# Reordering the last chunk's second layer in a fused two-layer recurrent kernel

### What does this kernel compute?

```python
xn = layernorm(x)                       # x: output of layer 0
diffs = xn[1:] - xn[:-1]                # differences of neighbours
mag = norm(diffs); normed = diffs / mag
w = pos_weights * tanh(2 * mag)         # over a window of the last 8 differences
sims = normed @ guidance.T / norms      # 512 guidance vectors: "dots"
g_weights = softmax(2 * sims)
influence = g_weights @ guidance
traj = sum_window((0.6*normed + 0.4*influence) * w) / max(sum_window(w), 1e-8)
gate = silu(xn @ (w_ternary * scale).T) # "f1"
out = x + traj * gate
```

### What was edited?

In the tail the differences of a tile are made as soon as it is transposed; the four gate products and their activations come in a block, each gate into a buffer of its own (in space that is free by then); the four similarity products follow in a block, each in a bank of its own (4, 5, 2, 3), and the four exponentials with them. The weighted sums alternate between banks 6-7 and 0-1, and VectorE does the last addition directly behind the product, where GpSimd did it. Exponentials and the two window matrices get three buffers instead of two, in all chunks. The layer-1 reciprocal root is worked for two tiles at once instead of for each, also in all chunks.

```diff
@@ GpSimd
-        def ln1_rstd(c, j):
-            e.wait_ge(q["bn1_d"], 4 * c + j + 1)
-            fence(e.tensor_scalar(pv_[:, 0:1], mv1[:, j, 1:2], 1e-5, None, ALU.add))
-            rsqrt(rstd1[:, j:j + 1], pv_[:, 0:1], 1, "r1_p")
+        def ln1_rstd(c, p):
+            e.wait_ge(q["bn1_d"], 4 * c + 2 * p + 2)
+            fence(e.tensor_scalar(pv_[:, 0:2], mv1[:, 2 * p:2 * p + 2, 1], 1e-5, None, ALU.add))
+            rsqrt(rstd1[:, 2 * p:2 * p + 2], pv_[:, 0:2], 2, "r1_p")
...
-                        for j in range(NT):
-                            ln1_rstd(c - 1, j)
+                        ln1_rstd(c - 1, 0)
+                        ln1_rstd(c - 1, 1)
...
-        for j in range(NT):
-            ln1_rstd(NCH - 1, j)
+        ln1_rstd(NCH - 1, 0)
+        ln1_rstd(NCH - 1, 1)
         window_stats(NCH - 1)
-        for i in range(NT):
-            last_add(NCH - 1, i)
@@ TensorE, tail
                 for j in range(NT):
-                    x1_flip(c - 1, j)
-                f1(c - 1, 0, 0)
-                for j in range(NT):
-                    e_flip(c - 1, j)
-                f1(c - 1, 1, 2)
+                    x1_flip(L, j)
+                e_flip(L, 0)
+                e_flip(L, 1)
+                f1(L, 0, 0)
+                e_flip(L, 2)
+                e_flip(L, 3)
+                f1(L, 1, 2)
+                f1(L, 2, 6)
+                f1(L, 3, 0)
...
                 den(L)
-                dots(L, 0)
-                dots(L, 1)
-                gws(L, 0)
-                num(L, 0, True)
-                f1(L, 2, 0)
-                dots(L, 2)
-                gws(L, 1)
-                num(L, 1, True)
-                f1(L, 3, 2)
-                dots(L, 3)
-                gws(L, 2)
-                num(L, 2, True)
-                gws(L, 3)
-                num(L, 3, True)
+                for i in range(NT):
+                    dots(L, i, DOT_BANKS[i])
+                gws(L, 0, DOT_BANKS[0])
+                for i in range(NT):
+                    if i + 1 < NT:
+                        gws(L, i + 1, DOT_BANKS[i + 1])
+                    num(L, i, NUM_BANKS[i])
@@ VectorE
+        def last_trajectory(c, i):
...
+            e.scalar_tensor_tensor(last_tg[i], _r(o, "p a b -> p (a b)"), rden[:, i:i + 1], last_g1[i],
+                                   ALU.mult, ALU.mult).then_inc(q["tg_d"], 1)
+            e.wait_ge(q["tg_d"], t + 1)
+            e.tensor_tensor(last_tg[i], last_tg[i], xtile(c, i), ALU.add).then_inc(q["x2_d"], 1)
...
+                diffs(L, 0)
                 ln1_apply(L, 2)
+                diffs(L, 1)
                 ln1_apply(L, 3)
-                for j in range(NT):
-                    diffs(L, j)
-                for j in range(NT):
-                    dif_evict(L, j)
+                diffs(L, 2)
+                dif_evict(L, 0)
+                diffs(L, 3)
+                dif_evict(L, 1)
+                dif_evict(L, 2)
+                dif_evict(L, 3)
...
                 window_matrix(L, 0)
+                window_matrix(L, 1)
                 window_sum(L)
+                softmax_matrix(L, 0)
+                softmax_matrix(L, 1)
+                gw_evict(L, 0, DOT_BANKS[0])
+                softmax_matrix(L, 2)
                 for i in range(NT):
-                    softmax_matrix(L, i)
-                    gw_evict(L, i)
                     if i + 1 < NT:
-                        window_matrix(L, i + 1)
-                    trajectory(L, i)
+                        gw_evict(L, i + 1, DOT_BANKS[i + 1])
+                    if i + 2 < NT:
+                        window_matrix(L, i + 2)
+                    last_trajectory(L, i)
+                    if i == 0:
+                        softmax_matrix(L, 3)
@@ ScalarE, tail
-                for j in range(NT):
-                    square(L, j)
+                square(L, 0)
+                square(L, 1)
+                last_gate1(L, 0, 0)
+                square(L, 2)
+                square(L, 3)
+                last_gate1(L, 1, 2)
                 weights(L)
...
-                gate1(L, 0, 0)
-                softmax_exp(L, 0)
-                softmax_exp(L, 1)
-                gate1(L, 1, 2)
-                softmax_exp(L, 2)
-                gate1(L, 2, 0)
-                softmax_exp(L, 3)
-                gate1(L, 3, 2)
+                last_gate1(L, 2, 6)
+                last_gate1(L, 3, 0)
+                for i in range(NT):
+                    softmax_exp(L, i, DOT_BANKS[i])
```

More of the change, by code:

```diff
@@ L99, in build_fused @@
     dif = sbt("dif", [128, 5, D], BF16)
-    exps = [sbt("exp%d" % i, [128, G], BF16) for i in range(2)]
+    exps = [sbt("exp%d" % i, [128, G], BF16) for i in range(3)]
     gwT = sbt("gwT", [128, GB, 128], BF16)
@@ L109, in build_fused @@
     mfirst = sbt("mfirst_s", [128, 128], F32)
-    onesb = sbt("onesb", [128, 128], F32)
-    mc = [sbt("mc%d" % i, [128, 160], BF16) for i in range(2)]
-    mg = [sbt("mg%d" % i, [128, 256], BF16) for i in range(2)]
+    mc = [sbt("mc%d" % i, [128, 160], BF16) for i in range(3)]
+    mg = [sbt("mg%d" % i, [128, 256], BF16) for i in range(3)]
     tdc = sbt("tdc", [128, DB], F32)
@@ L133, in build_fused @@
     rden = sbt("rden", [128, NT], F32)
-    sume = sbt("sume", [128, 2], F32)
-    rsum = sbt("rsum", [128, 2], F32)
+    sume = sbt("sume", [128, 3], F32)
+    rsum = sbt("rsum", [128, 3], F32)
     gn2 = sbt("gn2", [128, GB], F32)
@@ L155, in build_fused @@
              "gnrm_d", "asum_d", "scl_d", "wp_d", "wl_d",
-             "ppre", "pstep", "r0_p", "r1_p", "mag_p", "st_p", "x2_p", "ginv_p"]
+             "ppre", "pstep", "r0_p", "r1_p", "mag_p", "st_p", "x2_p", "ginv_p", "x2_d"]
     q = {n: es.enter_context(nc.semaphore(n)) for n in names}
@@ L215, in wait_consumed @@
             e.wait_ge(q["du_mm"], 4 * c + (u - 20 if u < 24 else u - 22))
+    DOT_BANKS = (4, 5, 2, 3)
+    NUM_BANKS = (6, 0, 6, 0)
+    last_g1 = [_r(h_sb[:, 2 * i:2 * i + 2, :], "p a t -> p (a t)") for i in range(NT)]
+    onesb = _r(gwT[:], "p g t -> p (g t)").bitcast(F32)[:, 0:128]
+    xn0_flat = _r(xn0T[:], "p b t -> p (b t)").bitcast(F32)
+    last_tg = [tg[0][:], tg[1][:], xn0_flat[:, 0:D], xn0_flat[:, D:2 * D]]
     def xtile(c, j):
@@ L245, in sp @@
             load_x(0, j)
-        for dst, src in ((tdc[:], td_c), (tfc[:], tf_c), (mcat[:], mcat_d), (mfirst[:], mfirst_d), (onesb[:], ones_d)):
+        for dst, src in ((tdc[:], td_c), (tfc[:], tf_c), (mcat[:], mcat_d), (mfirst[:], mfirst_d), (onesb, ones_d)):
             e.dma_start(out=dst, in_=src).then_inc(q["consts"], 16)
@@ L274, in sp @@
         for i in range(NT):
-            store(4 * (NCH - 1) + i)
+            t = 4 * (NCH - 1) + i
+            e.wait_ge(q["x2_d"], i + 1)
+            e.dma_start(out=out_d[t * 128:(t + 1) * 128, :], in_=last_tg[i]).then_inc(st[t % 2], 16)
         for b in range(2):
@@ L434, in den, with dots @@
             m.then_inc(q["den_mm"], 1)
-        def dots(c, i):
-            if i == 0:
+        def dots(c, i, bank):
+            if c == NCH - 1 and i >= 2:
+                e.wait_ge(q["g1_a"], 4 * c + 2)
+            elif i == 0:
                 e.wait_ge(q["dif_ev"], 4 * c + 4)
@@ L443, in dots @@
             for b in range(DB):
-                m = e.matmul(ps[:, 4 + i % 2, :], eT[:, b, i * 128:(i + 1) * 128], guid_nT[:, b, :],
+                m = e.matmul(ps[:, bank, :], eT[:, b, i * 128:(i + 1) * 128], guid_nT[:, b, :],
                              start=(b == 0), stop=(b == DB - 1))
@@ L449, in f1 @@
             t = 4 * c + i
-            if bank == 6:
+            if c == NCH - 1:
+                if i == 3:
+                    e.wait_ge(q["g1_a"], 4 * c + 1)
+            else:
                 if i > 0:
@@ L455, in f1 @@
                     e.wait_ge(q["kv_d"], 8 * (c + 1) + 7)
-            elif i >= 2:
-                e.wait_ge(q["g1_a"], t - 1)
             if c == 0 and i == 0:
@@ L465, in f1, with gws @@
             m.then_inc(q["f1_mm"], 1)
-        def gws(c, i):
+        def gws(c, i, bank):
             t = 4 * c + i
@@ L471, in gws, with num @@
             for gi in range(GB):
-                o = ps[:, 4 + i % 2, gi * 128:(gi + 1) * 128]
-                m = e.matmul(o, exps[t % 2][:, gi * 128:(gi + 1) * 128], mg[t % 2][:, 0:128],
+                o = ps[:, bank, gi * 128:(gi + 1) * 128]
+                m = e.matmul(o, exps[t % 3][:, gi * 128:(gi + 1) * 128], mg[t % 3][:, 0:128],
                              start=True, stop=(t == 0))
                 if t > 0:
-                    m = e.matmul(o, exps[1 - t % 2][:, gi * 128:(gi + 1) * 128],
-                                 mg[1 - t % 2][:, 128:256], start=False, stop=True)
+                    m = e.matmul(o, exps[(t - 1) % 3][:, gi * 128:(gi + 1) * 128],
+                                 mg[(t - 1) % 3][:, 128:256], start=False, stop=True)
             m.then_inc(q["gw_mm"], 1)
-        def num(c, i, own):
+        def num(c, i, bank):
             t = 4 * c + i
```

(78 more changed lines are left out.)

### What did one profiled run look like?

The page is one execution under the profiler, slowest core; times in us unless marked ns, Lnnn a source line. Parts: engine busy times, 40 slices in busy tenths (PEclk is TensorE's granted clock), DMA queues, the critical chain, the costliest instruction groups (busy, mean ns, idle before and its releaser), DMA issues.

```text
span 1854.1 us, 25587 instructions; the slowest of 8 cores (1844.0 to 1854.1 us)
## 1 busy us (share of the span) xinstructions
PE 1774.8 (96%) x8894; PEld 827.2 (45%) x8894; DVE 726.5 (39%) x1247; ACT 521.9 (28%) x775; POOL 251.6 (14%) x527
## 2 busy tenths in 40 slices
PE   5998999999999899999999999999999999999976
PEld 2444444444444344444444444444444444444432
DVE  2353635333253342533434324442335434253233
ACT  2332232222323123232233223322233213323123
POOL 1101121112110111101101102001110111010022
PEclk9999999999999999999999999999999999999988
DMA  8999889897899867567444444345343353434401
GB/s 161 203 200 195 150 154 186 180 186 165 172 238 191 192 155 187 139 208 180 153 139 154 133 156 141 123 157 161 135 156 124 130 182 123 151 104 138 145 1 46
DMA packets 48220, 287.16 MB, mean 155 GB/s; under 512 B 5728, under 2 KB 6112, under 8 KB 25056
## 3 DMA queue, kind: packets, MB, share of 16 engines
q1 hardware_dynamic: 35856, 203.71, 33.1%
q0 software_dynamic: 12096, 81.79, 27.0%
q10 hardware_dynamic: 144, 0.03, 0.0%
HBM read 323.26 MB, written 44.04 MB: 198 GB/s over the span
## 4 chain that ended last, share of the span: by engine, by line
PE 88%; DMA 4%; DVE 3%; issue 2%; POOL 2%; ACT 1%; POOLq 0%; DVEq 0%; SPq 0%; ACTq 0%
PE ps L573 34%; PE ps L526 16%; PE ps L635 15%; PE ps L620 6%; PE ps L463 6%; PE ps L500 3%; PE ps L444 3%; PE ps L390 2%; DMA ring<-w_gu 1%; DMA tg<-wlT 1%; DMA xb<-x 1%; PE ps L495 1%; PE ps L491 1%; DVE bst L684 1%; POOL p_y L292 1%
## 5 line engine op out<-in xcount | busy, mean ns | idle before, releaser
L573 PE MATMUL ps<-xn0T,ring 128*128 128x512 bf16 x3072 | 686.9, 380 | 10.1 <-DMA ring<-w_gu 5.2
L573 PEld LDWEIGHTS ps<-xn0T,ring 128*128 128x128 bf16 x3072 | 299.4, 98 | 368.5 <-issue 17.1
L526 PE MATMUL ps<-xn0T,ring 128*128 128x512 bf16 x1536 | 341.4, 382 | 1.4 <-ACT xn0T L940 1.4
L635 PE MATMUL ps<-ring,h 128*128 128x512 bf16 x1536 | 336.4, 379 | 0.0
L837 DVE TENSOR_TENSOR h<-ps,sgt 128x512 bf16<-128x512 f32 x192 | 132.6, 690 | 484.6 <-PE ps L573 388.6
L1051 ACT ACTIVATE sgt<-ps 128x512 bf16<-128x512 f32 x192 | 114.6, 597 | 462.2 <-PE ps L573 461.9
L526 PEld LDWEIGHTS ps<-xn0T,ring 128*128 128x128 bf16 x1536 | 150.1, 99 | 179.1 <-issue 6.9
L635 PEld LDWEIGHTS ps<-ring,h 128*128 128x128 bf16 x1536 | 149.4, 98 | 176.3
L463 PE MATMUL ps<-wl_tern,xn1T 128*128 128x512 bf16 x512 | 116.9, 382 | 0.0
L620 PE MATMUL ps<-ring,trs 128*128 128x512 bf16 x512 | 115.2, 384 | 0.0
L712 DVE TENSOR_TENSOR kvs<-ps,kc 128x512 bf16<-128x512 f32 x64 | 44.1, 690 | 179.2 <-PE ps L526 179.2
(11 more groups left out here) (136 smaller groups left out, 1287.7 us busy)
## 6 DMA issues: line engine op xcount, KB each, us to landing
ring<-b_gu SPq DMA_DIRECT2D x60, 1024.0 KB, 5.8
ring<-w_gu POOLq DMA_DIRECT2D x36, 1024.0 KB, 15.5
ring<-b_kvr SPq DMA_DIRECT2D x40, 768.0 KB, 4.2
ring<-b_d SPq DMA_DIRECT2D x28, 1024.0 KB, 5.5
ring<-w_d POOLq DMA_DIRECT2D x20, 1024.0 KB, 12.5
ring<-w_kvr POOLq DMA_DIRECT2D x24, 768.0 KB, 9.9
out<-tg SPq DMA_DIRECT2D x32, 512.0 KB, 6.7
b_gu<-ring SPq DMA_DIRECT2D x12, 1024.0 KB, 12.0
```

The lines of the kernel that those rows point to most:

```text
L526: m = e.matmul(ps[:, KVR_BANKS[n % 6], :], wv[:, k, i, :], xn0T[:, i, :], start=(i == 0), stop=(i == DB - 1))
L573: m = e.matmul(ps[:, (2 * hb + k) % 4, :], wv[:, hb % 2, k, i, :], xn0T[:, i, :], start=(i == 0), stop=(i == DB - 1))
L635: m = e.matmul(ps[:, j, :], h_sb[:, 8 * v + b, j * 128:(j + 1) * 128], wv[:, b, :], start=(v == 0 and b == 0), stop=(v == 2 and b == 7))
```

### How fast was the old version?

| what | value |
|---|---|
| three timed runs | 1855.95, 2042.69, 2128.98 us (median 2042.69) |
| profiled execution, its own time | 1855.71 us |
| its span (slowest core; all cores 1844.0 to 1854.1) | 1854.1 us |
| granted clock, mean of each core | 0.987 to 0.990 |
| TensorE (PE) busy | 1774.8 us, 96% |
| VectorE (DVE) busy | 726.5 us, 39% |
| ScalarE (ACT) busy | 521.9 us, 28% |
| GpSimd (POOL) busy | 251.6 us, 14% |
| last projection matmul of the last chunk ends | 1778.6 us |
| residual addition on VectorE, 128x512 f32 (L681) | 0.69 us |

### What did the forecast say?

The prediction took the whole span as bound by TensorE (busy 96%), though not in the tail. About 10 us less in the tail against nearly 8 us more at seven chunk starts gave 2 to 3 us less, about 1853 us, range 1843 to 1861.

### Faster or slower?

The changed kernel took 1844.31 us (median of four runs, 1842.60 to 1845.47).

The account below looks back on a forecast made before the run.

Parts of the forecast that it names:

- The 4.2 and 2.6 us: Tail, 1801-1806 and 1831-1836 us: TensorE's idle time, most expected back with gate products under square roots, similarities under exponentials.
- 9 to 10 us for this part: Tail, TensorE's waits: most of 4.2 and 2.6 us back, plus some 3 us from other short waits and slower clock.
- other short waits: Tail: TensorE's remaining short waits, with the slower clock behind them, to give some 3 us more.
- The step that failed first: End of tail: last addition, 2.34 us on GpSimd, becomes about 1.4 us on VectorE, giving about 1 us.
- The second step: Chunk starts: paired layer-1 roots lengthen TensorE's 1.42 us wait to about 2.5 us; seven times 1.1, nearly 8 us more.
- The guess that VectorE would pace the last blocks: Tail's final blocks: VectorE sets the pace there and takes about 1 us of the gain back.

### Why was the prediction right or wrong?

The forecast was about 1853 us: about 10 us less in the tail (the stretch from the first of the last chunk's final four feed-forward gates on ScalarE to the end of the span) and nearly 8 us more at the chunk starts, where the layer norm's roots are now worked in pairs, for two tiles at once. The kernel took 1844.31 us, about 11.5 us less than before. Both mechanisms were there and both directions right. Each of the two terms was off, in the same direction, and their small difference was therefore off by more than four times: -15.5 and +3.6 us measured (with up to 1.4 us more in the body, the part ahead of the tail, within its scatter) in place of -10 and +8.

The main cause of the gain is that TensorE waits less in the tail: up to its last matmul the tail fell from 69.2 to 59.1 us, 10.1 us, of which 7.8 us are waits (19.2 to 11.4 us). With two of the four gate products put back behind the similarities the tail grew again by 5.5 us, from 65.1 to 70.6 us: 3.3 us of idling while GpSimd works the roots and ScalarE the tanh, 1.5 us more for the similarity products after it (8.54 us in place of 7.07, begun at a mean granted clock of 0.61), and the rest unassigned. Of the other half no part was undone by itself; in the trace it is the wait for the softmax matrices, 5.6 us before and 1.1 us after, as VectorE no longer makes the last tile's matrix behind the product of the tile before it. The 4.2 and 2.6 us that the forecast read out of two idle windows of the kernel before were the right places. That its 9 to 10 us for this part met the 10.1 is partly luck: the second window showed only part of a 4.5 us wait, and the "other short waits" that were to give some 3 us together with the clock grew by 0.9 us, while TensorE's recorded busy time fell by 2.2 us.

The step that failed first: "about 1 us because the last addition ... becomes about 1.4 us on VectorE". The end of the program was sized by the addition alone, at about 1 us; the stretch behind the last matmul gave 5.3 us. The addition itself measured 1.23 in place of 2.34 us, close to the estimate. But it was also GpSimd's last work, and GpSimd's drain, the instruction that closes its program, ended 6.95 us behind it, 4.4 us later than the last store needed. With only the last tile's addition moved to VectorE in the kernel before, the tail fell by 5.4 us, from 80.6 to 75.2 us. With one GpSimd operation of 0.22 us put behind the changed kernel's last addition, the tail grew by 4.7 us, from 65.1 to 69.8 us. The trace of the kernel before had a hint that was passed over: 7.2 us lie between the end of the last addition (1846.88 us) and the end of the span (1854.1 us), and landing the store takes 2.6 us of it.

The second step sized TensorE's wait for the second normalization at each chunk's start: "it will wait about 2.5 us. Seven times 1.1 us is nearly 8 us more." The wait became 2.05 us in the chunk that was looked at, and 0.51 us a chunk more on average, 3.6 us in all. The chain for two tiles was taken as long as the chain for one, landing 3.4 us behind the second variance; it landed 3.1 us behind it, as a pair took 2.98 us where the single root took 3.36 us. VectorE's idling was 0.94 us, and not all of it reached TensorE. And one chunk's start was read and multiplied by seven. With the roots worked one by one the wait was 12.0 us again and the kernel took 1838.40 us, 0.9905 of the kernel before.

The guess that VectorE would pace the last blocks and take about 1 us back was near: TensorE's one remaining wait for a softmax matrix, 1.1 us, is for the last tile's, which VectorE begins only behind the first tile's product (1.28 us) and addition (1.23 us). From there on VectorE's operations follow each other with one gap of 0.33 us, and TensorE does not wait for them again. No run isolated this term. The 4.3 us at the end and the 4.1 us at the chunk starts are most of the 9 us between forecast and measurement.

### What carries over to other kernels?

Look at which engine's queue ends the program, and from what: the time from the last useful instruction to the end of the span is a term of its own, and an engine whose closing drain is long, here GpSimd's with 6.9 to 7.0 us, should get its last work early. Batching small operations to save an engine that is mostly idle can delay the first result, and the first result is what the busy engine waits for; the paired roots saved GpSimd instructions and cost TensorE 3.6 us of waiting. When two larger terms cancel in a forecast, the net is no better than the worse of them: size each by the row that ends it, in more than one place.

### What did the runs show of the hardware that was not expected?

GpSimd's drain at the end of the program ended 6.9 to 7.0 us behind its last operation in all six programs looked at. The drains of ScalarE, TensorE and VectorE at the same place in the kernel before took 2.4, 2.8 and 1.3 us, but each ended within 0.1 us of that engine's last operation, and SyncE's took 0.007 us.

In the tail of the kernel before, the same VectorE operation took 0.41 us alone and 2.40 us beside GpSimd's addition (timeline; on each of the eight cores one of four took 0.41 us and three took 2.38 to 2.40):

```profile
1812.36 0.41 DVE L757 TENSOR_SCALAR mg<-mcat_s,rsum,c2s 128x256 bf16<-128x256 f32 x1 [0.18 <-DVE rsum L748]
...
1818.28 2.35 POOL L346 TENSOR_TENSOR tg<-tg,xb 128x1024 f32<-128x1024 f32 x1 [11.04 <-DVE tg L779]
1818.38 2.40 DVE L757 TENSOR_SCALAR mg<-mcat_s,rsum,c2s 128x256 bf16<-128x256 f32 x1 [0.18 <-DVE rsum L748]
```

It begins 0.10 us behind the addition and ends at 1820.78 us, 0.15 us behind the addition's end at 1820.63 us, so it seems to have waited it out. In the changed kernel, with the additions on VectorE, the same operation took 0.41 to 0.42 us in all 31 executions. The Trainium skill, "SBUF — State Buffer", section "SBUF: two separate sides", says that VectorE and GpSimd share a pair of ports as an exclusive lock, held for the whole instruction by whichever starts first, in certain modes of VectorE; the two rows agree with that. At the last tile, where the operation took 2.38 us, an estimate from these rows (2.38 less 0.41) is that about 2 of the 4.5 us that TensorE waited for the matrix come from this; no run isolated it.
